# Constant matmuls into an unused bank while TensorE is idle, from the first slot stage on

## The diff under test

A helper `keep_busy(bank, n)` issues n f32 matmuls of constants, the identity (128 x 128) against 256 columns of `d_Wq`, into a PSUM bank that nothing reads before it is written anew. It is called on TensorE at nine places in program order: at the start of `pool_pairs` (second time only), three times in the folding at its start (first time only), between its scoring and its pooling, behind the last expert and in the two steps that follow, at the start of `cross`, and at the start of `project`. Nothing waits for these matmuls but TensorE's own next instruction.

```diff
+    def keep_busy(bank, n):
+
+        for _ in range(n):
+            nc.tensor.matmul(ps[:, bank, 0:D], ident[:, :], dW["d_Wq"][:, 0, :], start=True, stop=True)
...
 # pool_pairs, TensorE
+                    if not first:
+                        keep_busy(5, 10)
                     if first:
                         (transposes of rows16)
                         i.then_inc(sem("fold_pe"), 1)
+                        keep_busy(5, 3)
                         pe.wait_ge(sem("fold_dve"), 1)
                         ...
                         i.then_inc(sem("fold_pe"), 1)
+                        keep_busy(5, 3)
                         pe.wait_ge(sem("fold_dve"), 2)
                         ...
                         i.then_inc(sem("fold_pe"), 1)
+                        keep_busy(5, 3)
                         pe.wait_ge(sem("fold_dve"), 3)
...
+                    keep_busy(6, 8)
                     for c in range(KD):
                         nc.tensor.matmul(ps[:, 6 + c, 0:PAIRS], ident[:, :], zeros[:, :], start=True, stop=False)
                     turn_probs(0, 0)
 # experts, TensorE
                         down(g)
+                    keep_busy(4, 9)
                     pe.wait_ge(sem("slot_dve"), v0 + 5)
                     ...
                     i.then_inc(sem("slot_pe"), 1)
+                    keep_busy(4, 2)
                     pe.wait_ge(sem("slot_dve"), v0 + 6)
                     ...
                     i.then_inc(sem("slot_pe"), 1)
+                    keep_busy(4, 3)
                     pe.wait_ge(sem("slot_dve"), v0 + 8)
 # cross, TensorE
+                    keep_busy(4, 4)
                     turn(0, 0)
                     turn(1, 1)
 # project, TensorE
+                    keep_busy(7, 20)
                     pe.wait_ge(sem("qkv_loaded"), 48)
                     turn(0, 0)
```

## The program it belongs to

```python
x = L0_attn_x                                            # (1, 4096, 256)
x = x + 0.5 * _L0_ffn_ref(_layernorm(x), ...)            # 256 -> 1024 -> 256, relu
x = x + _L0_attn_ref(_layernorm(x), ...)                 # convolution, recurrence, gate
x = x + 0.5 * _L0_ffn_ref(_layernorm(x), ...)
x = x + 0.5 * _L1_ffn_ref(_layernorm(x), ...)            # slots, see below
x = x + _L1_attn_ref(_layernorm(x), ...)                 # 16 heads of 16, rotary, softmax over 4096 keys
x = x + 0.5 * _L1_ffn_ref(_layernorm(x), ...)            # slots again

def _L1_ffn_ref(x, ...):
    q = broadcast(slot_query)                            # 16 slots
    o = q + _mha(q, x, x, d_Wq, ...)                     # pooling: the slots attend to the 4096 tokens
    h = _layernorm(o) * e_ln_g + e_ln_b
    u = silu(h @ e_W1 + e_b1); g = silu(h @ e_Wg + e_bg) # one expert to each slot, 256 -> 1024
    o = o + ((u * g) @ e_W2 + e_b2)
    return _mha(x, o, o, c_Wq, ...)                      # cross: the tokens attend to the 16 slots
```

## Where the time went without the edit

| | us |
|---|---|
| time, median of 3 runs (4109.12 to 4109.79) | 4109.44 |
| the profiled execution: its own time | 4104.64 |
| its span in the trace | 4102.7 |
| TensorE busy | 3869.0 (94%) |
| VectorE busy | 3014.4 (73%) |
| ScalarE busy | 2742.5 (67%) |
| mean granted TensorE clock | 0.955 of full |

### Its profile

How to read it: one execution, slowest core, us unless ns; L and a number is a source line. 1 busy time by engine, 2 the same in 40 slices (tenths; PEclk the granted TensorE clock), 3 DMA queues, 4 the chain that set the end, 5 groups by cost and what they waited for, 6 DMA issues and landing times. The chain is left out here.

```text
span 4102.7 us, 73780 instructions
## 1 busy us (share of the span) xinstructions
PE 3869.0 (94%) x25940; PEld 1542.0 (38%) x25940; DVE 3014.4 (73%) x5717; ACT 2742.5 (67%) x5203; POOL 258.3 (6%) x361
## 2 busy tenths in 40 slices
PE   8985998888899999999999999999999999998878
PEld 5653665555322222222222222222222222224546
DVE  3249443247898899989899899998989998953426
ACT  1234212113539999999999999999999999995202
POOL 0001000011710000000000000000000000000001
PEclk9998998889869999999999999999999999999979
DMA  3000003621510110101101101101101011002361
GB/s 99 0 0 0 0 0 123 254 116 46 159 25 5 30 30 9 30 15 24 30 5 31 32 5 30 33 5 30 30 9 29 16 23 30 5 9 85 137 275 41
DMA packets 89495, 190.59 MB, mean 46 GB/s; under 512 B 21641, under 2 KB 49513, under 8 KB 86297
## 3 DMA queue, kind: packets, MB, share of 16 engines
q1 hardware_dynamic: 89240, 186.98, 14.9%
HBM read 164.49 MB, written 17.56 MB: 44 GB/s over the span
## 5 line engine op out<-in xcount | busy, mean ns | idle before, releaser
L1637 ACT ACTIVATE pb<-ps 128x512 f32<-128x512 f32 x4096 | 2127.9, 609 | 130.5 <-PE ps L1816 115.1
L1878 DVE TENSOR_REDUCE mp<-ps 128x1 f32<-128x512 f32 x2976 | 1906.9, 686 | 216.7 <-PE ps L1749 195.6
L1816 PE MATMUL ps<-q_high,k_high 64*128 64x512 bf16 x4096 | 1287.7, 379 | 0.0
L1811 PE MATMUL ps<-q_rest,k_rest 35*128 35x512 bf16 x4096 | 1226.0, 380 | 0.0
L1749 PE MATMUL ps<-k_high,q_high 64*128 64x512 bf16 x3472 | 1206.6, 380 | 0.4 <-ACT raised L1624 0.2
L1769 PE MATMUL ps<-pb,vst 128*32 128x512 f32 x8200 | 1092.1, 605 | 0.8 <-ACT pb L1637 0.8
L1811 PEld LDWEIGHTS ps<-q_rest,k_rest 35*128 35x128 bf16 x4096 | 305.4, 93 | 994.7 <-ACT pb L1637 841.8
L1749 PEld LDWEIGHTS ps<-k_high,q_high 64*128 64x128 bf16 x3472 | 324.8, 94 | 461.2 <-DVE mp L1878 292.6
L1816 PEld LDWEIGHTS ps<-q_high,k_high 64*128 64x128 bf16 x4096 | 382.8, 95 | 106.4 <-issue 0.3
L1624 ACT ACTIVATE raised<-ps 128x512 f32<-128x512 f32 x496 | 295.3, 595 | 141.1 <-PE ps L1749 141.1
L1876 DVE CUSTOM_DVE_ANT_0 raised<-ps,raised 128x512 f32<-128x512 f32 x496 | 340.5, 686 | 26.5 <-ACT raised L1624 6.7
(11 more groups left out here) (336 smaller groups left out, 2817.0 us busy)
## 6 DMA issues: line engine op xcount, KB each, us to landing
ring<-in_e_W SPq DMA_DIRECT2D x12, 2048.0 KB, 21.3
ring_again<-in_e_W SPq DMA_DIRECT2D x12, 2048.0 KB, 21.4
k_high<-qk_parts SPq DMA_DIRECT2D x60, 256.0 KB, 4.0
ring<-in_e_Wg SPq DMA_DIRECT2D x6, 2048.0 KB, 24.0
qk_parts<-part SPq DMA_DIRECT2D x32, 384.0 KB, 2.6
ring_again<-in_e_Wg SPq DMA_DIRECT2D x6, 2048.0 KB, 23.8
k_rest<-qk_parts SPq DMA_DIRECT2D x64, 128.0 KB, 4.4
invb<-inverse_sums SPq DMA_DIRECT2D x32, 256.0 KB
```

Of the source, the lines that this page charges most:

```text
L1637: nc.scalar.activation(pb[:, (4 * kt + j) % PRING, :], ps[:, SC + j, :], ACT.Exp).then_inc(sem("exp_done"), 1)
L1811: nc.tensor.matmul(ps[:, SC + j, :], k_rest[r:r + LOW_ROWS, b, keys], q_rest[r:r + LOW_ROWS, b, queries], start=True, stop=False)
L1816: nc.tensor.matmul(ps[:, SC + j, :], k_high[r:r + ROW_TILE, b, keys], q_high[r:r + ROW_TILE, b, queries], start=False, stop=True).then_inc ...
L1878: nc.vector.tensor_reduce(most, scored, AX.X, ALU.max).then_inc(sem("slot_used"), 1)
```

## Measured

About level: a run takes 0.32% less time than it did.

| | before | after |
|---|---|---|
| time, median (7 runs each) | 4109.44 us | 4094.94 us |
| lowest to highest | 4104.44 to 4111.52 | 4092.41 to 4096.71 |
| ratio of the times, 95% interval | | 0.9968 [0.9958, 0.9977] |
| profiled execution, span | 4102.7 us | 4091.8 us |
| TensorE busy | 3869.0 us | 3892.0 us |

The kernel is 14.5 us (0.35%) faster by the medians, 10.9 us by the two traces. The added matmuls stand in line 161 of the changed kernel; other lines have moved on by 5 to 16 (L751 is now L761, L760 is L770, L965 is L977, L971 is L984, L977 is L991, L162 is L167).

A forecast was written before the change was run, and what follows sets the result against it. The prediction took TensorE to be on the path in the touched stretches, alternating with VectorE, ScalarE or a DMA; wins of 8 + 10 + 3 = 21 us gave 4089 us, 8 times in 10 between 4079 and 4100.

The forecast's parts named there:

- One added matmul costs 0.45 us at full clock, and 8 of them fit into the wait ahead of the pooling: Ahead of the pooling: one added matmul costs 0.45 us (0.9 at half clock); 8, 3.6 us, fit the 4.08 us wait.
- Pooling wins 4.0 us a layer: Behind the filled pooling wait: two transpose rounds win 0.93 us each, the first pooling matmuls 2.14 us; 8 us in both layers.
- Behind the experts 3.6 us a layer: Behind the last expert: 9 matmuls (4.1 us) fit into 4.37 us; two in a 0.28 us gap cost about 0.6 us.
- The fold, the projection and the second pooling win 3 us together: Three places starting behind a block boundary, where the clock may already be down: put at 3 us together.
- the other side: Added matmuls start at half clock behind boundaries and overrun, clock falls in short gaps: about 4118 us; chance of slower 0.03.
- The start of cross wins 1.4 us a layer: At the start of cross: about 1.4 us more, making 10 us in both layers with the stretch behind the experts.
- The clock falls after about 4 us without work: In the touched stretches: after about 4 us without work TensorE instructions take twice as long; transposes 1.97 against 1.04 us.

## Looking back

### Why the prediction was right in direction, and what it mis-sized

The prediction was 4089 us, between 4079 and 4100, for a fall of 20 us; the kernel took 4094.94 us, a fall of 14.5 us. The main cause of the outcome is the one that it named: in the waits TensorE's clock falls from 2.4 to 1.2 GHz, and matmuls of constants in these waits hold it up, so that the steps behind them, links of a chain, take less time. In the trace the pooling behind a wait of 4.95 us went from 41.36 us at a mean clock of 0.88 to 37.51 us at 1.00, with the wait as long as before; the stretch behind the experts went from 11.37 us at 0.55 to 8.14 us at 1.00.

With the added matmuls only in the fold, ahead of the pooling and behind the experts the ratio was 0.9973 [0.9962, 0.9983], 11 us; with those at the block boundaries alone it was 0.9991 [0.9981, 1.0001], which is no change that can be told from none; with the whole change 0.9968 [0.9958, 0.9977]. The sum of the first two falls is close to the third. Ten traces were taken in all, of kernels with and without the added matmuls at each place, and they give these sizes (the head of cross reaches from its first transposes of the tokens to its first transposes of probabilities; the kernel with that head filled is left out of its row, and one with half as many ahead of the pooling out of the first):

| stretch | without, us (number) | with, us (number) | mean win |
|---|---|---|---|
| wait and pooling | 44.68 to 46.31 (10) | 42.46 to 44.17 (8) | 2.3 a layer |
| behind the experts | 11.27 to 11.99 (8) | 8.14 to 8.15 (12) | 3.5 a layer |
| fold and first scoring | 54.52 to 56.48 (5) | 52.17 to 56.79 (5) | 1.6, once |
| head of cross, its first wait alone | 26.30 to 33.39 (12) | 27.81 to 31.07 (6) | 1.1 a layer, less 0.4 for a later start |
| wait and scoring, second pooling | 51.50 to 52.43 (6) | 51.15 to 52.28 (4) | none to be told |
| wait and first chunk, projection | 19.32 to 20.99 (6) | 20.84 to 21.94 (4) | -0.8, once |

With the terms of all places this is 2 x 2.3 + 2 x 3.5 + 1.6 + 2 x 0.7 - 0.8 = 13.8 us, where the prediction added up 21 us; 14.5 us were measured. The row of the head of cross scatters by more than its win, so its 1.4 us are uncertain. One cost was in no term: the experts of both layers, up to the end of their last wait, took 198.97 to 199.78 us in the five traces without added matmuls ahead of the pooling and 200.41 to 202.42 us in the five with them, 1.7 us more on average. Why is not shown.

Step by step:

- **One added matmul costs 0.45 us at full clock, and 8 of them fit into the wait ahead of the pooling.** 8 took 3.62 us, and ScalarE still ended the wait (0.63 us left). Right.
- **Pooling wins 4.0 us a layer.** 3.85 and 3.69 us between the trace before and the one after, but 2.3 us on average over all traces. This is the term that was sized too large. The trace before happened to show the long form of this stretch (46.31 us; 44.68 in a second trace of the unchanged kernel), and with the wait filled the clock still fell in four of eight places in the next wait of 1.73 us (about 44 us).
- **Behind the experts 3.6 us a layer.** 3.23 and 3.13 us between the two traces, 3.5 us on average. Right, and the steadiest part: the longest wait left open in it is 0.83 us.
- **The fold, the projection and the second pooling win 3 us together.** They won 2.9 us between the two traces, but otherwise than was argued, so that the 3 us were met by luck. The fold with its scoring won 4.20 us there, and nothing in two other kernels with the same fold (56.8 us). The projection lost 0.65 us: 20 matmuls began 3.9 us after the last work, in part at half clock (mean 0.78), took 11.35 us, and delayed the first transposes by 4.56 us for 3.91 us won in the first chunk. At the second pooling 10 took 7.29 us (mean clock 0.61) and delayed the transposes by 3.68 us for 3.00 us won. This is the overrun that the prediction put on the other side, 4.56 and 3.68 us where it feared 9 and 5.
- **The start of cross wins 1.4 us a layer.** Not seen between the two traces: the two heads of cross took 60.21 us after and 56.75 us before. The matmuls added there delay the first transposes by 0.16 and 0.35 us, and behind them come unfilled waits of 2.16, 1.64 and 2.72 us, among which the clock fell (mean 0.78 and 0.82). The difference doesn't belong to the change: in a second trace of the unchanged kernel the two heads took 61.17 us. That the open waits are what costs was shown by filling them: with 12 more matmuls a layer the heads took 24.75 and 24.55 us at a clock of 1.00 and the kernel 4085.10 us, ratio 0.9935 [0.9918, 0.9951].
- **The clock falls after about 4 us without work.** This is the step that failed, and it lies under the others. It holds for the waits of 4.1 us ahead of the pooling, behind which the first transposes took 1.79 to 1.97 us in all ten places without added matmuls, against 1.09 us with all 8. But the clock also fell in stretches whose single waits were 1.6 to 2.7 us, and in one execution of the same code it did and in another it did not: with 4 of the 8 matmuls ahead of the pooling, which left 2.4 us idle, the transposes behind took 1.09 us in one layer and 1.97 us in the other. So the prediction took lengths from one trace as fixed, counted a filled wait as safe for the work behind the next one, and left out the thinly occupied stretches; the experts, 3.45 us longer between the two traces, were not in it.

The same code, unchanged, had a first head of 26.30 us in one trace and of 30.65 us in another. The Trainium skill, "TensorE: Matmul & The Clock Gate", section "What's actually happening", says that the monitor behind this clock "doesn't reset when your kernel starts", so that the point at which the clock changes depends on where in the monitor's own rhythm the first matmul lands. The two traces are in keeping with it, but none shows the monitor, so for this kernel it is an explanation that was not tested.

What stays open: the medians of the parts don't add up. Alone, the fold with the pooling gave a ratio of 0.9984, the stretch behind the experts 0.9972, both together 0.9973; each has an interval of about 0.001 either way, so that scatter may make up a part of the gap. The 12.8 us of the stretch behind the experts alone are more than the 7 us that its own length explains; both traces had of that kernel were of its slower executions (4103 us, heads of 33.4 and 31.5 us), so that the rest isn't placed. How full a wait must be was not settled either: half full held the clock in one layer and not in the other.

### What to carry to other kernels

Where TensorE alternates with other engines, read the granted clock of the stretch beside the lengths of the same instruction early and late in it: a twofold length means that filling the wait ahead can pay, by the length of the work behind it and only if that work is on the chain. Fill all the waits of such a stretch, the ones of 1.6 to 2.7 us too, and end the filling before the wait ends: here 12 further matmuls a layer in three such waits took the two heads of cross from 60.21 to 49.30 us. At the block boundaries of this kernel the filling started about 4 us late and in part at half clock, so that it overran: 20 matmuls delayed the work behind them by 4.56 us. And since lengths differ between executions of the same kernel, one pair of traces isn't enough to size such a win: the pooling won 3.8 us a layer in one pair and 2.3 us on average.

### What the runs showed of the hardware that was not expected

- A stretch with waits of 1.64 and 2.72 us ran once at a mean clock of 0.88 and once at 0.72, without any change to the kernel: 26.30 and 30.65 us. Thirteen executions of the kernel before, timed together, spread from 4103.24 to 4115.43 us.
- The 8 added matmuls ahead of the pooling ran at full clock (3.62 us), and so did the first transposes behind them (1.09 us); 1.73 us without work later the next transposes took 1.97 us, so at half clock, in one kernel, and 1.09 us in another.
- Added matmuls that began at half clock were at full clock only after some of them: the first 6 instructions added in the fold took 2.93 us and the next 6, behind a short step, 1.54 us in the changed kernel, but again 2.91 us in the kernel with filled heads, which has the same code there.
